# Two quads of attention values gathered in one PSUM bank, the first loads split over two queues, and the orders of all engines laid anew

## The diff under test

Two quads now share one bank. The buffer of values has 32 columns for each head (9 in use, the rest zero) and 9 columns of zeros ahead of the first; the first quad of a pair reads its 32 columns so that the 9 come first, the second so that they come behind 9 zeros, and both accumulate in the same 32 partitions. So `heads_T` has 2 slabs instead of 4 for a sequence and layer, with half the copies and half the transposes of L684, and the rows of `wo` are ordered to match. The number of matmuls of L617 stays.

The first loads are split: batch 0's tokens come in two halves of 64 KB, one on SyncE's queue and one on ScalarE's; `first` holds only the identity and `key_col`; the projection weights are a load of their own (`proj`) on ScalarE's queue; batch 1's tokens are issued right behind the identity, and the loads of `w1` wait for `proj`. `x4` takes the place of `x1`. All tables of slots and banks are new, with 42 warming matmuls for 38.

```diff
+VQ = 2
+VPAIRS = HG // VQ
...
 VALUES_AT = {
-    (0, 0): [727, 893, 1024, 1122],
-    (0, 1): [1279, 1369, 1513, 1603],
-    (1, 0): [4096, 4309, 4529, 4634],
-    (1, 1): [4805, 5008, 5040, 5077],
+    (0, 0): [720, 893, 1029, 1126],
+    (0, 1): [1309, 1446, 1466, 1540],
+    (1, 0): [4031, 4231, 4470, 4575],
+    (1, 1): [4764, 4952, 4987, 5024],
 }
...
-SYNC_AT = {('pack1', 0): 3372, ('store', 0): 5394, ('store', 1): 5559}
+SYNC_AT = {('pack1', 0): 3284, ('store', 0): 5336, ('store', 1): 5500}
...
-        x0, x1, x2, x3, x4 = (each(f"x{n}", [P, TC * P]) for n in range(5))
+        x0, x1, x2, x3 = (each(f"x{n}", [P, TC * P]) for n in range(4))
+        x4 = x1
...
-        val = each("val", [P, TC * H * VH + VW - VH])
+        val = each("val", [P, VH + TC * H * VW])
...
-        heads_T = each("heads_T", [P, HG, T])
+        heads_T = each("heads_T", [P, VPAIRS, T])
...
-            load_tokens(0)
+            sp.dma_start(x0[0][:, 0:P], t["x"][0, 0:P, :]).then_inc(S["x0_half_loaded"][0], 16)
             load(first[:, :], t["first"], S["first_loaded"])
             load_tokens(1)
-            sp.wait_ge(S["x0_loaded"][0], 16)
+            sp.wait_ge(S["proj_loaded"], 16)
             load_weight(w1, "w1")
...
-                name = f"V{l}{g}"
+                x, s = divmod(g, VQ)
+                name = f"V{l}{x}"
...
-                wait_bank("single", name, b)
+                if s == 0:
+                    wait_bank("single", name, b)
                 for c in range(TC):
                     for j in range(HJ):
-                        h = HJ * g + j
-                        last = mm(banks[bank_of(name, b)][32 * j:32 * j + VW, 0:T], val[b][:, (c * H + h) * VH:(c * H + h) * VH + VW],
-                                  probs[:, quad_number(l, b, g) % PROBQ * HJ + j, c, :], start=(c == 0), stop=(c == TC - 1))
+                        at = (c * H + HJ * g + j) * VW + VH * (1 - s)
+                        last = mm(banks[bank_of(name, b)][32 * j:32 * j + VW, 0:T], val[b][:, at:at + VW],
+                                  probs[:, quad_number(l, b, g) % PROBQ * HJ + j, c, :], start=(s == c == 0), stop=(s == VQ - 1 and c == TC - 1))
...
-                    for g in (HG - 2, HG - 1):
-                        pe.wait_ge(freed(f"V{l}{g}", b), freed_count(f"V{l}{g}", b))
-                    for g in range(HG):
-                        last = tr(o[:, g * P:(g + 1) * P], heads_T[b][:, g, c * P:(c + 1) * P], ident)
+                    for x in range(VPAIRS):
+                        pe.wait_ge(freed(f"V{l}{x}", b), freed_count(f"V{l}{x}", b))
+                        last = tr(o[:, x * P:(x + 1) * P], heads_T[b][:, x, c * P:(c + 1) * P], ident)
...
-            def heads_out(l, b, g):
-                act.wait_ge(S["values_ready"], quad_number(l, b, g) + 1)
-                f(heads_T[b][:, g, :], banks[bank_of(f"V{l}{g}", b)][:, 0:T]).then_inc(freed(f"V{l}{g}", b), 1)
+            def heads_out(l, b, x):
+                act.wait_ge(S["values_ready"], quad_number(l, b, VQ * x + VQ - 1) + 1)
+                f(heads_T[b][:, x, :], banks[bank_of(f"V{l}{x}", b)][:, 0:T]).then_inc(freed(f"V{l}{x}", b), 1)
...
+            act.dma_start(x0[0][:, P:2 * P], t["x"][0, P:2 * P, :]).then_inc(S["x0_half_loaded"][1], 16)
+            act.dma_start(proj[:, :], t["proj"]).then_inc(S["proj_loaded"], 16)
...
-FIRST_AT, FIRST_COLS = columns({"wqk0": 2 * P, "ident": P, "wv0": P, "key_col": 1})
+FIRST_AT, FIRST_COLS = columns({"ident": P, "key_col": 1})
+PROJ_AT, PROJ_COLS = columns({"wqk0": 2 * P, "wv0": P})
```

More of the change, by code:

```diff
@@ L97 @@
 VALUES_AT = {
-    (0, 0): [727, 893, 1024, 1122],
-    (0, 1): [1279, 1369, 1513, 1603],
-    (1, 0): [4096, 4309, 4529, 4634],
-    (1, 1): [4805, 5008, 5040, 5077],
+    (0, 0): [720, 893, 1029, 1126],
+    (0, 1): [1309, 1446, 1466, 1540],
+    (1, 0): [4031, 4231, 4470, 4575],
+    (1, 1): [4764, 4952, 4987, 5024],
 }
 VALUE_BANKS = {
[L105 to L108, removed]
+    (0, 0): [6, 6],
+    (0, 1): [0, 1],
+    (1, 0): [4, 6],
@@ L109 @@
+    (1, 1): [6, 3],
 }
 HIDDEN_AT = {
[4 rows of a table removed]
[4 rows of a table added]
 }
 HIDDEN_BANKS = {
-    (0,): [5, 4, 3, 6, 5, 3, 1, 7, 5, 3, 6, 5, 0, 1, 5, 0, 5, 6, 0, 5, 6, 3, 7, 3, 2, 5, 2, 3, 0, 1, 3, 7],
-    (1,): [5, 1, 3, 5, 1, 7, 6, 2, 0, 7, 4, 0, 7, 4, 4, 0, 7, 2, 6, 4, 5, 7, 6, 3, 5, 4, 5, 1, 6, 6, 7, 6],
+    (0,): [5, 7, 1, 5, 4, 3, 3, 4, 1, 5, 0, 5, 4, 5, 1, 2, 3, 5, 6, 7, 2, 6, 2, 0, 7, 6, 4, 7, 6, 3, 2, 4],
+    (1,): [4, 5, 6, 1, 0, 5, 3, 0, 1, 7, 2, 6, 1, 0, 6, 5, 2, 2, 3, 7, 6, 0, 4, 3, 2, 7, 5, 7, 7, 5, 7, 0],
 }
 RESULTS_AT = {
[4 rows of a table removed]
[4 rows of a table added]
@@ L128 @@
 }
 RESULT_BANKS = {
-    (0,): [2, 7, 4, 1, 1, 6, 4, 0],
-    (1,): [4, 3, 5, 0, 2, 3, 1, 0],
-}
-SINGLE_AT = {('P0xa', 0): 232, ('P0xb', 0): 242, ('P0k', 0): 264, ('P0q', 0): 286, ('P0v', 0): 308, ('k00', 0): 343,
[14 rows of a table removed]
-SINGLE_BANKS = {('P0xa', 0): 7, ('P0xb', 0): 1, ('P0k', 0): 6, ('P0q', 0): 7, ('P0v', 0): 3, ('k00', 0): 1, ('q00', 0): 0,
[12 rows of a table removed]
+    (0,): [2, 7, 6, 0, 5, 1, 6, 7],
+    (1,): [2, 3, 4, 1, 1, 6, 4, 2],
+}
+SINGLE_AT = {('P0xa', 0): 195, ('P0xb', 0): 225, ('P0k', 0): 260, ('P0q', 0): 282, ('P0v', 0): 304, ('k01', 0): 331,
[14 rows of a table added]
@@ L165 @@
+SINGLE_BANKS = {('P0xa', 0): 4, ('P0xb', 0): 3, ('P0k', 0): 5, ('P0q', 0): 6, ('P0v', 0): 1, ('k01', 0): 5, ('k00', 0): 4,
[12 rows of a table added]
 MAXIMA_AT = {
[4 rows of a table removed]
[4 rows of a table added]
 }
 PROBS_AT = {
[4 rows of a table removed]
[4 rows of a table added]
 }
 HEADS_AT = {
[L180 to L183, removed]
+    (0, 0): [938, 1171],
+    (0, 1): [1570, 1588],
+    (1, 0): [4285, 4620],
+    (1, 1): [5017, 5068],
 }
 RELUS_AT = {
[4 rows of a table removed]
[4 rows of a table added]
 }
 GATINGS_AT = {
-    (0,): [2121, 2146, 2171, 2269, 2535, 2620, 2718, 2802],
@@ L195 @@
-    (1,): [2956, 3090, 3348, 3446, 3618, 3714, 3920, 4026],
-}
-SCALAR_AT = {('P0xa', 0): 251, ('P0xb', 0): 264, ('P0k', 0): 299, ('P0q', 0): 317, ('P0v', 0): 343, ('q00', 0): 379,
[10 rows of a table removed]
-VECTOR_AT = {('places', 0, 0): 237, ('places', 0, 1): 245, ('places', 0, 2): 253, ('places', 0, 3): 260, ('places', 0, 4): 276,
[3 rows of a table removed]
-    ('J0b', 0, 0): 1396, ('m03', 1, 0): 1438, ('Mxa', 0, 0): 1543, ('Mxb', 0, 0): 1551, ('Mxb', 0, 1): 1559, ('Mxa', 0, 1): 1567,
-    ('R', 0, 0): 1607, ('O0a', 1, 0): 1732, ('shift', 0, 0): 1739, ('O0a', 1, 1): 1756, ('O0b', 1, 0): 1776, ('O0b', 1, 1): 1803,
-    ('J0b', 1, 0): 1951, ('J0a', 1, 0): 2024, ('Mxa', 1, 0): 2357, ('Mxb', 1, 0): 2366, ('Mxb', 1, 1): 2374, ('Mxa', 1, 1): 2382,
-    ('R', 1, 0): 2446, ('shift', 1, 0): 2468, ('B2', 0, 0): 2486, ('P1q', 0, 0): 3192, ('P1q', 0, 1): 3208,
-    ('rope_low', 0, 0): 3284, ('P1k', 0, 0): 3298, ('P1k', 0, 1): 3314, ('rope_k', 0, 0): 3334, ('rope_low', 0, 1): 3370,
[8 rows of a table removed]
@@ L228 @@
-STATS_AT = {('0', 0, 0): 147, ('0', 0, 1): 155, ('0', 1, 0): 268, ('0', 1, 1): 284, ('M', 0, 0): 1405, ('M', 0, 1): 1413,
-    ('M', 1, 0): 2043, ('M', 1, 1): 2079, ('1', 0, 0): 2843, ('1', 0, 1): 2854, ('1', 1, 0): 4047, ('1', 1, 1): 4055,
-    ('F', 0, 0): 4985, ('F', 0, 1): 4993, ('F', 1, 0): 5262, ('F', 1, 1): 5282}
-APPLY_AT = {
-    ('0', 0): [217, 227],
-    ('0', 1): [351, 382],
-    ('M', 0): [1474, 1484],
-    ('M', 1): [2240, 2290],
-    ('1', 0): [2916, 2929],
-    ('1', 1): [4126, 4136],
-    ('F', 0): [5055, 5065],
-    ('F', 1): [5344, 5354],
+    (0,): [2047, 2102, 2127, 2221, 2580, 2622, 2669, 2795],
@@ new lines @@
+    (1,): [2976, 3213, 3309, 3387, 3647, 3807, 3899, 3969],
+}
+SCALAR_AT = {('P0xa', 0): 217, ('P0xb', 0): 260, ('P0k', 0): 296, ('P0q', 0): 313, ('P0v', 0): 340, ('k01', 0): 354,
[10 rows of a table added]
+VECTOR_AT = {('places', 0, 0): 143, ('places', 0, 1): 151, ('places', 0, 2): 159, ('places', 0, 3): 190, ('places', 0, 4): 208,
[3 rows of a table added]
+    ('J0a', 0, 0): 1396, ('m03', 1, 0): 1405, ('Mxb', 0, 0): 1555, ('Mxb', 0, 1): 1563, ('Mxa', 0, 0): 1594, ('Mxa', 0, 1): 1602,
+    ('O0b', 1, 0): 1629, ('O0a', 1, 0): 1728, ('R', 0, 0): 1735, ('O0a', 1, 1): 1757, ('shift', 0, 0): 1765, ('O0b', 1, 1): 1772,
+    ('J0a', 1, 0): 1881, ('J0b', 1, 0): 2007, ('Mxb', 1, 0): 2375, ('Mxa', 1, 0): 2383, ('Mxb', 1, 1): 2391, ('Mxa', 1, 1): 2399,
+    ('R', 1, 0): 2523, ('B2', 0, 0): 2549, ('shift', 1, 0): 2576, ('P1q', 0, 0): 3098, ('P1q', 0, 1): 3114, ('P1v', 0, 0): 3147,
+    ('P1k', 0, 0): 3181, ('P1k', 0, 1): 3197, ('rope_k', 0, 0): 3234, ('rope_low', 0, 0): 3282, ('rope_low', 0, 1): 3296,
+    ('B2', 1, 0): 3629, ('m10', 0, 0): 3667, ('m11', 0, 0): 3920, ('m12', 0, 0): 4100, ('P1q', 1, 0): 4184, ('P1q', 1, 1): 4199,
+    ('P1k', 1, 0): 4218, ('P1k', 1, 1): 4234, ('rope_k', 1, 0): 4254, ('rope_low', 1, 0): 4270, ('rope_low', 1, 1): 4290,
[5 rows of a table added]
@@ new lines @@
```

(74 more changed lines are left out.)

## The computation

```python
x = L0_attn_q                                                      # 16 x 256 x 128
x = x + _L0_attn_ref(_layernorm(x), Wq, Wk, Wv, Wout)             # 16 heads of 8
x = x + _L0_ffn_ref(_layernorm(x), Wr, br, W1, b1, W2, b2)        # 8 experts, entmax gates
x = x + _L1_attn_ref(_layernorm(x), qkv_w, qkv_b, out_w, out_b)   # 16 heads of 8, rotary
x = x + _L1_ffn_ref(_layernorm(x), w_gate, w_up, w_down)          # silu(gate) * up, 384 wide

# attention, for each head h:
scores = norm * jnp.einsum('hbqk,hbnk->hbqn', Q, K)
attn = jax.nn.softmax(scores, axis=-1)
heads = jnp.einsum('hbqn,hbnv->hbqv', attn, V)
out = jnp.einsum('hbqv,hve->bqe', heads, W_out)
```

## Where the time went without the edit

| what | us |
|---|---|
| median of 3 runs | 144.88 (144.75 to 146.49) |
| the profiled execution's own time | 144.67 |
| its span, slowest core | 142.9 |
| spans of the 8 cores | 142.3 to 142.9 |
| PE busy | 135.8 |
| DVE busy | 95.5 |
| ACT busy | 88.0 |
| POOL busy | 33.5 |

### One profiled run, no edit

One profiled execution on the slowest core, in us unless ns is written; L12 is line 12 of the kernel. 1 busy time (PEld: TensorE's weight loads), 2 busy tenths in 40 slices (PEclk: granted clock), 3 DMA queues, 4 the chain that ended last, 5 costly groups with the idle time before them and its releaser, 6 DMA issues.

```text
span 142.9 us, 3319 instructions; the slowest of 8 cores (142.3 to 142.9 us)
## 1 busy us (share of the span) xinstructions
PE 135.8 (95%) x1242; PEld 108.1 (76%) x1250; DVE 95.5 (67%) x257; ACT 88.0 (62%) x180; POOL 33.5 (23%) x40
## 2 busy tenths in 40 slices
PE   7999899999899999999999999999899999998994
PEld 2388555565479999999999999999666856655872
DVE  5769999888555186553362371768789799864861
ACT  3158758697796767535337546334755977898340
POOL 8411800009239946009010100000052000010100
PEclk9999999999999999999999999999999999999999
DMA  4799999930000000000000006000000000000011
GB/s 90 150 257 294 353 163 285 303 132 0 2 5 0 0 0 5 0 0 5 0 0 2 5 0 220 5 2 0 0 0 5 0 0 5 0 0 5 0 37 37
DMA packets 4350, 8.45 MB, mean 59 GB/s; under 512 B 368, under 2 KB 2672, under 8 KB 4336
## 3 DMA queue, kind: packets, MB, share of 16 engines
q1 hardware_dynamic: 4336, 8.25, 20.4%
HBM read 6.41 MB, written 0.26 MB: 47 GB/s over the span
## 4 chain that ended last, share of the span: by engine, by line
PE 85%; DVE 6%; ACT 3%; issue 2%; DMA 2%; POOL 0%; DVEq 0%; ACTq 0%
PE pair L645 20%; PE pair L617 11%; PE pair L629 6%; PE pair L595 5%; PE pair L630 5%; PE pair L633 5%; PE pair L582 4%; DVE top L969 3%; PE pair L702 3%; PE pair L709 3%; PE pair L671 3%; PE pair L605 3%; PE pair L684 2%; PE pair L737 2%; ACT probs L761 2%
## 5 line engine op out<-in xcount | busy, mean ns | idle before, releaser
L761 ACT ACTIVATE hidden<-pair,second 128x256 f32<-128x256 f32 x64 | 28.4, 474 | 22.2 <-PE pair L633 16.5
L969 DVE TENSOR_REDUCE top<-pair 128x4 f32<-128x1024 f32 x32 | 38.2, 1221 | 5.0 <-PE pair L582 4.6
L761 ACT ACTIVATE probs<-pair 128x1024 f32<-128x1024 f32 x32 | 31.7, 1024 | 7.5 <-PE pair L595 7.2
L645 PE MATMUL pair<-w,hidden 128*128 128x128 f32 x256 | 34.9, 276 | 0.0
L645 PEld LDWEIGHTS pair<-w,hidden 128*128 128x128 f32 x256 | 31.7, 191 | 0.4
L629 PE MATMUL pair<-xM_hi,w_hi 128*128 128x256 f32 x64 | 21.9, 341 | 0.0
L633 PE MATMUL pair<-xM_lo,w_hi 128*128 128x256 f32 x64 | 18.1, 282 | 0.0
L630 PE MATMUL pair<-xM_hi,w_lo 128*128 128x256 f32 x64 | 18.0, 282 | 0.0
L617 PE MATMUL pair<-probs,val 128*32 128x256 f32 x256 | 16.8, 384 | 0.9 <-ACT probs L761 0.5
L983 DVE SCALAR_TENSOR_TENSOR x<-pair,gates,x 128x128 f32<-128x128 f32 x32 | 9.7, 346 | 10.9 <-PE pair L645 10.2
L582 PE MATMUL pair<-pack 32*128 32x256 f32 x128 | 14.0, 322 | 0.5 <-issue 0.2
(11 more groups left out here) (118 smaller groups left out, 188.6 us busy)
## 6 DMA issues: line engine op xcount, KB each, us to landing
w<-in_w SPq DMA_DIRECT2D x8, 512.0 KB, 9.3
pack<-qk_parts SPq DMA_DIRECT2D x6, 256.0 KB, 3.2
third<-in_third SPq DMA_DIRECT2D x1, 898.0 KB, 12.9
wgu<-in_wgu SPq DMA_DIRECT2D x1, 384.0 KB, 11.3
first<-in_first SPq DMA_DIRECT2D x1, 256.5 KB, 4.1
x<-in_x SPq DMA_DIRECT2D x2, 128.0 KB, 3.3
out<-x SPq DMA_DIRECT2D x2, 128.0 KB, 1.8
wd<-in_wd SPq DMA_DIRECT2D x1, 192.0 KB, 12.2
```

The lines of the kernel that those rows point to most:

```text
L645: last = mm(banks[WORK_BANKS["result", b, e][0]][:, tile * P:(tile + 1) * P], hidden[:, (NCH * b + c) % RING, tile * P:(tile + 1) * P], w2 ...
L761: return nc.scalar.activation(dst, src, func, **kw)
L969: v.tensor_reduce(top[b][:, g, :, columns_of].rearrange("p c j -> p j c"), pair_banks("score", l, b, g, p), AX, ALU.max).then_inc(S["max_d ...
```

## Measured

New time over old: 1.0085, so slower.

The changed kernel is slower. Over 20 runs its median is 147.00 us (145.05 to 148.27), the kernel before had 145.07 us in the same comparison. The ratio of times is 1.0085 with a 95% interval of 1.0051 to 1.0119. The ratios in this document leave out runs more than 1.5% above the fastest of their kernel, among them three near 160 us in which one die was slow as a whole; 8 of the changed kernel's 20 are left out here, so the ratio is smaller than the 1.3% between the medians.

A forecast was written before the change was run, and what follows sets the result against it. The prediction took TensorE to bound nearly the whole span, busy 135.8 of 142.9 us. Its terms, 1.8 + 0.5 - 1.0 = 1.3 us less, gave 143.6 us from 144.88, with a range of 142.5 to 144.9 us.

The forecast's parts named there:

- my estimate is 0.5 us: At the start: token halves of 64 KB on two queues and a quarter-size identity bring statistics and first weight load forward 0.5 us.
- 42 warming matmuls for 38 as a cost: On TensorE: four added warming matmuls, counted within the 1.0 us put against the savings; no size of their own.
- 1.8 us for 16 transposes: Transposes of L684 where heads are finished: 16 of 32 drop from TensorE's chain at 0.11 us each, saving 1.8 us.
- 1.0 us given back: Added warming matmuls, second quads holding banks longer and delaying copies, and new waits in the attention stages cost 1.0 us.
- The rival that it named: Both attention stages: TensorE waits for second quads' exponentials, 8 pairs at about 0.3 us, 2.4 us; time stays about 145.0 us.

## Review

### Why the prediction was wrong

**The main cause.** The new order of VectorE puts three copies of the identity ahead of batch 0's normalised tokens, and the identity lands late in most cores. In six of eight cores these tokens (`xn`) came at 5.8 to 6.2 us, where the two cores with an early identity had them at 4.8 and 4.9. With that order alone put into the kernel before, it took 147.08 us (ratio 1.0102, 1.0056 to 1.0148), as much as the whole change with its 147.00. It is enough by itself, but it isn't all of the loss: with `xn` put first again in the changed kernel the median was 148.03 us (ratio 1.0057, 0.9994 to 1.012) and 25% of the core spans were over 144.0 us, for 42%. Two more parts of the change, one warming matmul fewer ahead of the first transpose and the later loads of `w1`, keep cores long, as told below. With `xn` first, the old loads and ten warming matmuls the ratio was 0.9996 (0.9938 to 1.0054).

**How 1.3 us became 3.0.** In the slowest core TensorE had not left the lower level of its clock when it came to stand for 1.6 us before its first transpose, and it worked at that level until 10.1 us, two warming matmuls in 1.06 us instead of 0.60. A core that stood for 1.8 us, but whose clock had risen at 4.6 us, ahead of the gap, kept it and had its first maxima 1.3 us earlier. The clock can also fall behind the gap: in the kernel before with only VectorE's order changed, one core went back to work at the upper level behind a gap of 1.88 us, and its granted clock is 0.53 from 8.1 to 11.5 us. In all kept profiles 13 cores have spans over 144.0 us, and in 12 of them TensorE worked at the lower level for 2 us or more behind its first transpose. The Trainium skill, "TensorE: Matmul & The Clock Gate", section "What's actually happening", says that half the clock is the default state and activity releases it; the traces agree with that: the first warming matmuls of every core take about 0.63 us each and those behind the first maxima 0.39. The change also has nine warming matmuls ahead of the first transpose where the kernel before has ten. With the old loads and `xn` first, nine left 38% of the core spans over 144.0 us, ten left 6%; that the tenth does it by an earlier rise of the clock is argued from the traces, not tried by itself. The slowest of eight cores sets the time, so a loss of 1.5 us in a third of the cores is in nearly every run: 19 of the changed kernel's 20 have a core over 144.0 us, and 11 of 25 of the kernel before.

**The step that failed: "my estimate is 0.5 us" for the start.** The prediction said that halves of the tokens and a small identity bring the statistics and the first transpose forward. The statistics did come, at 3.0 to 3.2 us for 3.0 to 3.5. The first transpose came at 6.2 to 6.7 us in six cores, for 5.3 to 6.2 before. The prediction read what waits for each load, and not which instruction stands ahead of which on VectorE, though the tables of the two kernels show it: before, the slots of `xn` are 217 and 227 and those of the copies begin at 237; after, the copies begin at 143 and `xn` is at 179. Nor did the first transpose wait for the identity alone in the core that was read. Its weight load had, but the transpose itself ended its wait on `xn`, so an earlier identity alone could not have moved it:

```profile
5.67 0.45 PE L661 MATMUL pair<-first,xn 128*128 128x128 f32 x1 [0.23 <-DVE xn L961]
```

The prediction also took the size of the load for its time. A quarter of the bytes landed no earlier, by the pages of the slowest cores, before and after (size, us from issue to landing):

```profile
first<-in_first SPq DMA_DIRECT2D x1, 256.5 KB, 4.1
...
first<-in_first SPq DMA_DIRECT2D x1, 64.5 KB, 4.3
```

The first use of the identity is at 5.2 to 5.7 us in six cores, and at 3.9 and 4.2 in two. And it counted 42 warming matmuls for 38 as a cost, but not that one fewer stands ahead of the first transpose.

**A cost that it didn't have: the loads of w1.** They wait for the projection weights (`proj`) now and are issued about 2.5 us later, at 5.4 to 6.0 us for 3.0 to 3.5. In the changed kernel two cores wait for batch 1's packing, the matmuls up to 0.4 us; once `xn` is moved forward five cores wait, up to 1.4 us. With `xn` first 8 of 88 core spans were over 146 us and the median was 148.03; once `w1` was issued early again no core waited, 1 of 72 was over 146 us and the median was 146.29, on another chip. The ratios of the two to the kernel before, 1.0057 and 0.9993, have overlapping intervals.

**The terms of the body.** 1.8 us for 16 transposes against 1.0 us given back made 0.8 us net. The transposes went as said, 32 to 16 at the same 273 ns. Net, the stretch from the first maxima to the end became 0.5 us shorter, 132.1 to 131.6. In two cores with complete records TensorE's busy time there fell from 127.5 to 126.5 us, though its warming matmuls grew from 8.3 us (24) to 9.0 us (27). TensorE's idle time there grew from 4.7 to 5.1 us. So my estimate is 1.7 us for the transposes, near the 1.8 forecast, with 0.7 us for warming matmuls and 0.4 us for waits given back, 1.1 for the 1.0 forecast. No run takes the sharing of banks out by itself.

**The rival that it named.** It had TensorE waiting for the exponentials of each second quad, 2.4 us in all. All of TensorE's idle time behind the first maxima grew by only 0.4 us, and the body became 0.5 us shorter, so a loss of that size is ruled out. The time ended on the other side for another reason.

**The range.** 142.5 to 144.9 us was laid round the chain of one core. Before the change the spans of the eight cores lay within 0.6 us; after it they were spread over 3.1 us, and the range had no term for that.

**What stays open.** With the split loads, single cores reached 147 to 149.6 us at mean clocks of 0.954 to 0.977 in two kernels (`xn` first, and twelve warming matmuls). That the wait for batch 1's packing lets the clock fall there is only argued; no kept trace has such a core, and in the trace with `w1` issued early one clock fell without it, from 13.5 to 16.9 us. Why the identity lands late in some cores and not in others wasn't tried, nor why the clock rose by 5.5 us in some cores of the changed kernel and only at 10.1 in others.

### What to carry to other kernels

On an engine that works in order, put nothing that waits for a transfer ahead of work that doesn't need it, however early a plan believes the transfer to land: here the same landing cost nothing or 1.3 us depending on two table entries. A gap of TensorE near the start can cost more than itself: here the clock either rose only well behind it or fell behind it, in 2 of 6 late cores of the changed kernel and 5 of 6 with its order in the kernel before. In a metric of the slowest core even a chance of that is paid in nearly every run. A warming matmul counts by where it stands, so count those ahead of the first gap and not the total. When a change makes one load smaller, look at what the loads behind it now wait for.

### What the runs showed of the hardware that was not expected

- **A small load can land as late as a large one.** `first`, the load with the identity, had 256.5 KB in the kernel before. Issued at 1.2 us, it let the copies start at 4.1 to 6.3 us when they stood ahead of `xn`; with 64.5 KB they started at 3.9 to 5.7 us. By the packets in the trace of the changed kernel's slowest core, 90% of the 128 packets of `first` had ended by 3.6 us and the last at 5.1; the load counted as landed at 5.5. The Trainium skill, "DMA: Bandwidth & Descriptors", section "Why a DMA increments its semaphore by 16 and not by 1", says that up to 16 engines finish independently and only the full count means that the data is there; the packets agree with that, the wait ended behind the last of them.
- **The mean granted clock of a core can be 1.000 while its first 10 us were at the lower level.** The records of the changed kernel's slowest core begin with its rise at 10.1 us. The durations of one repeated instruction show it: 0.53 us for a warming matmul there, 0.30 us at the same place in a core at the upper level.
- **A busy TensorE can be slow.** With VectorE's new order in the kernel before, TensorE of core 0 was busy from 8.1 to 11.5 us for 3.40 of 3.40 us at a clock of 0.53, and its gap, 5.0 to 6.9 us, lay ahead of that stretch.
- **The length of the gap doesn't decide alone.** Three cores of the changed kernel stood for 1.70 to 1.90 us and went on at the upper level, their clocks having risen at 4.2 to 5.5 us; two stood for 1.57 and 1.68 us and were at the lower level until 10.1 us.
